# Head reads summed by 0/1 matrices in four column quarters of TensorE, with one product behind them

## The edit

A read is now the moving operand, 512 tokens at once, and the stationary one is a 0/1 matrix of 32 columns (`pick`) that sums each head's eight rows. Two reads share a quarter of the array and of the bank: the first of them writes its 16 rows and zeros beside them, the second adds its own. `SLOTS` puts consecutive reads into different quarters, and the value rows of the weights are permuted to match. When all eight are in, VectorE adds the direct term to the bank (`sum_heads`, new) and TensorE applies the output weights once (`attend_out` in place of `attend_direct`). Six read buffers replace four. The packed weights lose 8 x 128 columns and gain 64. The program orders of all four engines are new; below is what they are around the recurrence.

```diff
-READS = 4
+READS = 6
+
+SLOTS = (0, 2, 1, 3, 4, 6, 5, 7)
+PICKED = 2 * HEADS
...
-    ("attend", (("out_b", P), ("out_w_rep", HD * P), ("out_w", P))),
+    ("attend", (("out_b", P), ("pick", 2 * PICKED), ("out_w", P))),
...
+            def sum_heads(a):
+                dve.wait_ge(attended, HD * (a + 1))
+                dve.wait_ge(direct_ready, a + 1)
+                nc.vector.tensor_tensor(direct[a % 2][:], y1_bank[:], direct[a % 2][:], ALU.add).then_inc(heads_summed, 1)
+
...
-                for j in range(NT):
-                    ins = nc.tensor.matmul(y1_bank[:, tile(j)], read[:, e % READS, tile(j)], out_w_rep_sb[:, e, :],
-                                           start=(e == 0 and j == 0), stop=False, skip_group_check=True)
-                ins.then_inc(attended, 1)
-
-            def attend_direct(a):
-                pe.wait_ge(direct_ready, a + 1)
-                for j in range(NT):
-                    ins = nc.tensor.matmul(y1_bank[:, tile(j)], direct[a % 2][:, tile(j)], out_w_sb[:],
-                                           start=False, stop=(j == NT - 1), skip_group_check=True)
-                ins.then_inc(y1_ready, 1)
+                slot = SLOTS[e]
+                nc.tensor.matmul(y1_bank[slot // 2 * PICKED:(slot // 2 + 1) * PICKED, :], pick_sb[:, slot % 2, :],
+                                 read[:, (HD * a + e) % READS, :], start=(slot % 2 == 0), stop=(slot % 2 == 1),
+                                 skip_group_check=True).then_inc(attended, 1)
+
+            def attend_out(a):
+                pe.wait_ge(heads_summed, a + 1)
+                per_tile(y1_bank, direct[a % 2], lambda j: out_w_sb).then_inc(y1_ready, 1)
...
-    out_rep = np.broadcast_to(out_t.reshape(HEADS, 1, HD, P), (HEADS, HD, HD, P)).reshape(P, HD, P)
-    of_values = np.arange(P).reshape(HEADS, HD).T.reshape(-1)
+    of_values = np.arange(P).reshape(HEADS, HD).T[np.argsort(SLOTS)].reshape(-1)
     rows_of = np.zeros((2, HD // 2, HEADS, HD, HEADS), np.float32)
     for e in range(HD):
-        rows_of[:, e % (HD // 2), :, e, :] = np.eye(HEADS, dtype=np.float32)
+        rows_of[:, SLOTS[e] % (HD // 2), :, e, :] = np.eye(HEADS, dtype=np.float32)
+    pick = np.zeros((P, 2, 2, HEADS), np.float32)
+    for n in range(2):
+        pick[:, n, n, :] = np.kron(np.eye(HEADS, dtype=np.float32), np.ones((HD, 1), np.float32))
```

More of the change, by code:

```diff
@@ L339, in read_state @@
                     pool.wait_ge(attended, HD * a + e + 1 - READS)
-                nc.gpsimd.tensor_tensor(read[:, e % READS, :], state[:, e % STATES, :], query[:, a * T:(a + 1) * T],
+                nc.gpsimd.tensor_tensor(read[:, (HD * a + e) % READS, :], state[:, e % STATES, :], query[:, a * T:(a + 1) * T],
                                         ALU.mult).then_inc(read_ready_pool, 1)
@@ L619, in _ @@
             first_high(0)
+            cast_rows(0)
             first_high(1)
@@ L658, in _ @@
             norm_out(0, 1)
+            move_x1(1)
             silu(0, 0)
-            move_x1(1)
             silu(0, 1)
+            silu(0, 2)
+            silu(0, 3)
             high_product(0, 0)
-            silu(0, 2)
+            round_weights(2)
+            norm_out(1, 1)
             high_product(0, 1)
-            silu(0, 3)
-            norm_out(1, 1)
             move_x2(1)
@@ L887, in read_state @@
                     dve.wait_ge(attended, HD * a + e + 1 - READS)
-                nc.vector.tensor_tensor(read[:, e % READS, :], state[:, e % STATES, :], query[:, a * T:(a + 1) * T],
+                nc.vector.tensor_tensor(read[:, (HD * a + e) % READS, :], state[:, e % STATES, :], query[:, a * T:(a + 1) * T],
                                         ALU.mult).then_inc(read_ready, 1)
@@ L1047, in _ @@
             read_state(0, 0)
+            read_state(0, 1)
+            read_state(0, 2)
             scan(0, 3)
             low_values(0, 1)
+            read_state(0, 3)
             route_on(0)
-            read_state(0, 1)
             scan(0, 4)
+            scan(0, 5)
             route_on(1)
-            read_state(0, 2)
+            read_state(0, 4)
+            read_state(0, 5)
+            scan(0, 6)
+            scan(0, 7)
+            read_state(0, 6)
+            read_state(0, 7)
+            direct_product(0)
+            value_steps(1)
             route_on(2)
-            read_state(0, 3)
-            value_steps(1)
+            sum_heads(0)
             route_on(3)
-            read_state(0, 4)
-            scan(0, 5)
             low_values(1, 0)
-            scan(0, 6)
+            low_values(1, 1)
+            norm_sum(0, 0)
             route_on(4)
-            scan(0, 7)
-            read_state(0, 5)
+            norm_stats(0, 0)
             route_on(5)
-            read_state(0, 6)
-            direct_product(0)
-            read_state(0, 7)
+            norm_moments(0, 0)
+            route_on(6)
+            norm_varied(0, 0)
+            route_on(7)
             scan(1, 0)
+            norm_shift(0, 0)
             scan(1, 1)
[L1072 to L1078, removed]
             read_state(1, 0)
             scan(1, 2)
-            norm_shift(0, 0)
-            value_steps(2)
             scan(1, 3)
-            read_state(1, 1)
-            read_state(1, 3)
-            scan(1, 4)
             norm_sum(1, 0)
@@ L1090, in _ @@
             norm_varied(1, 0)
+            read_state(1, 1)
+            read_state(1, 3)
+            norm_shift(1, 0)
+            value_steps(2)
+            scan(1, 4)
             scan(1, 5)
-            norm_shift(1, 0)
+            read_state(1, 4)
             scan(1, 6)
+            read_state(1, 6)
+            mask_gram(0)
             scan(1, 7)
-            read_state(1, 4)
             direct_product(1)
+            residual_of_metric(0)
             low_values(2, 0)
-            read_state(1, 6)
-            scan(2, 0)
-            mask_gram(0)
-            read_state(1, 7)
+            low_values(2, 1)
+            norm_sum(2, 0)
+            read_state(1, 7)
+            norm_stats(2, 0)
+            norm_moments(2, 0)
+            sum_heads(1)
+            norm_varied(2, 0)
+            scan(2, 0)
+            norm_shift(2, 0)
+            norm_sum(0, 1)
+            top_remainder()
+            norm_stats(0, 1)
+            norm_moments(0, 1)
+            norm_varied(0, 1)
+            rounding_flag()
+            direct_product(2)
+            low_x3(0)
+            norm_shift(0, 1)
+            read_state(2, 0)
             scan(2, 1)
-            read_state(2, 0)
-            residual_of_metric(0)
             scan(2, 2)
             read_state(2, 1)
[L1107 to L1125, removed]
             product(0, 0)
-            product(0, 1)
             norm_sum(1, 1)
@@ L1131, in _ @@
             norm_varied(1, 1)
-            scan(2, 5)
+            product(0, 1)
+            value_steps(3)
             norm_shift(1, 1)
+            scan(2, 3)
+            scan(2, 4)
             product(0, 2)
-            scan(2, 6)
             product(0, 3)
-            scan(2, 7)
             low_product(0, 2)
             low_product(0, 3)
-            direct_product(3)
+            scan(2, 5)
+            read_state(2, 3)
+            scan(2, 6)
+            mask_gram(1)
+            read_state(2, 4)
@@ L1154, in _ @@
             norm_varied(2, 1)
+            direct_product(3)
+            norm_sum(0, 2)
+            low_gelu(0, 1, 3)
             norm_shift(2, 1)
-            norm_sum(0, 2)
-            read_state(3, 1)
-            low_values(3, 1)
+            scan(3, 1)
+            scan(3, 2)
             norm_stats(0, 2)
             norm_moments(0, 2)
+            read_state(3, 1)
+            norm_varied(0, 2)
+            scan(3, 3)
             low_x3(1)
-            norm_varied(0, 2)
-            scan(3, 2)
@@ L1164, in _ @@
             norm_out(0, 2)
+            read_state(3, 2)
+            read_state(3, 3)
             low_gelu(0, 2, 2)
             low_gelu(0, 2, 3)
-            scan(3, 3)
-            product(1, 0)
-            read_state(3, 2)
+            scan(3, 4)
+            scan(3, 5)
             norm_sum(3, 0)
-            product(1, 1)
-            product(1, 2)
             norm_sum(1, 2)
             norm_stats(1, 2)
+            norm_moments(1, 2)
+            norm_varied(1, 2)
+            product(1, 0)
@@ L1175, in _ @@
+            product(1, 1)
+            norm_out(1, 2)
+            product(1, 2)
+            product(1, 3)
             low_product(1, 2)
-            product(1, 3)
-            norm_moments(1, 2)
-            read_state(3, 3)
-            norm_varied(1, 2)
             low_product(1, 3)
-            scan(3, 4)
-            norm_out(1, 2)
+            scan(3, 6)
+            read_state(3, 4)
+            read_state(3, 5)
+            read_state(3, 6)
+            scan(3, 7)
+            read_state(3, 7)
@@ L1573, in without_weights @@
                 attend(0, 0)
+                attend(0, 1)
+                attend(0, 2)
+                project_metric()
```

(150 more changed lines are left out.)

163 lines of the change are left out of this document (74 added, 89 removed).

## What the kernel has to compute

```python
def _L0_attn_ref(x, key_w, key_b, vq_w, out_w, out_b):
    vq = x @ vq_w.T
    v, q = jnp.split(vq, 2, axis=-1)
    k = jax.nn.sigmoid(x @ key_w.T + key_b)
    k, v = k.reshape(n, t, H, D), v.reshape(n, t, H, D)      # H = 16, D = 8
    upd = (1.0 - k)[..., :, None] * v[..., None, :]
    decay = k[..., :, None]
    _, kv = jax.lax.associative_scan(combine, (decay, upd), axis=1)
    qh = q.reshape(n, t, H, D)
    h = jnp.einsum('nthd,nthde->nthe', qh, kv).reshape(n, t, HID)
    return h @ out_w.T + out_b

x = layernorm(x + L0_attn(x))     # the recurrence
x = layernorm(x + L0_ffn(x))      # one expert of eight, 128x128
x = layernorm(x + L1_attn(x))     # linear attention through a metric
x = layernorm(x + L1_ffn(x))      # gated MLP, 128 -> 512 -> 512 -> 512 -> 128
```

## The kernel as it stood

| | before |
|---|---|
| time, median of 3 | 192.94 us (192.36 to 193.81) |
| profiled execution, span | 191.6 us |
| TensorE busy | 173.9 us (91%), 957 matmuls |
| VectorE busy | 143.6 us (75%) |
| ScalarE busy | 125.0 us (65%) |
| GpSimd busy | 69.9 us (36%) |
| mean granted TensorE clock | 0.987 |

### One profiled run, no edit

How to read it: one execution, slowest core, us unless ns; L and a number is a source line. 1 busy time by engine, 2 the same in 40 slices (tenths; PEclk the granted TensorE clock), 3 DMA queues, 4 the chain that set the end, 5 groups by cost and what they waited for, 6 DMA issues and landing times. The chain is left out here.

```text
span 191.6 us, 2901 instructions
## 1 busy us (share of the span) xinstructions
PE 173.9 (91%) x957; PEld 138.4 (72%) x957; DVE 143.6 (75%) x371; ACT 125.0 (65%) x207; POOL 69.9 (36%) x65
## 2 busy tenths in 40 slices
PE   7779796999999999999999999999899999999940
PEld 7447483768977788898888899877678785586930
DVE  0699999999999997679979986767480674813561
ACT  3895924964838588648886561476886579885720
POOL 1020002650330572525173650352457245375520
PEclk9999999999999999999999999999999999999995
DMA  4879400210000001000000000000001000001102
GB/s 118 255 188 422 202 2 12 71 55 3 0 0 0 5 14 41 0 0 3 0 0 2 3 0 0 0 0 3 0 2 56 5 0 0 0 18 37 55 3 58
DMA packets 6704, 7.83 MB, mean 41 GB/s; under 512 B 544, under 2 KB 5664, under 8 KB 6432
## 3 DMA queue, kind: packets, MB, share of 16 engines
q1 hardware_dynamic: 6688, 7.63, 12.3%
HBM read 6.58 MB, written 1.05 MB: 40 GB/s over the span
## 5 line engine op out<-in xcount | busy, mean ns | idle before, releaser
L878 DVE TENSOR_TENSOR_SCAN state<-rep_bank,keep 128x256 f32<-128x256 f32 x62 | 38.6, 671 | 0.0
L347 POOL TENSOR_TENSOR rstd<-varied,power 128x4 f32<-128x4 f32 x15 | 16.0, 1065 | 57.1 <-DVE varied L937 57.1
L1335 PEld LDWEIGHTS y_bank<-attend_pack,read 128*128 128x128 f32 x256 | 31.4, 192 | 4.5 <-issue 2.6
L1335 PE MATMUL y_bank<-attend_pack,read 128*128 128x128 f32 x256 | 32.8, 276 | 0.7 <-DVE read L888 0.3
L585 ACT ACTIVATE hid_even_high<-c_bank,scales_pack 128x512 fp32r<-128x512 f32 x15 | 10.3, 690 | 17.8 <-PE c_bank L1430 17.8
L356 POOL TENSOR_TENSOR hid_odd_low<-hid,hid_odd_high 128x512 fp32r<-128x512 f32 x12 | 15.9, 1323 | 15.2 <-ACT hid L591 15.1
L591 ACT ACTIVATE hid<-c_bank,scales_pack 128x512 f32<-128x512 f32 x31 | 21.2, 685 | 0.0
L888 DVE TENSOR_TENSOR read<-state,query 128x512 f32<-128x512 f32 x28 | 20.7, 750 | 0.0
L1430 PE MATMUL c_bank<-hid_even_high,hidden_rounded 128*128 128x512 f32 x64 | 19.2, 411 | 0.5 <-ACT gate L574 0.5
L1430 PE MATMUL c_bank<-hid_even_low,hidden_rounded 128*128 128x512 f32 x64 | 18.7, 398 | 0.0
L1430 PE MATMUL c_bank<-hid_odd_low,hidden_rounded 128*128 128x512 f32 (+1 forms) x64 | 18.1, 391 | 0.4 <-DVE hid_odd_low L1033 0.4
(11 more groups left out here) (195 smaller groups left out, 362.0 us busy)
## 6 DMA issues: line engine op xcount, KB each, us to landing
hidden_pack<-hidden SPq DMA_DIRECT2D x2, 1024.0 KB, 10.1
xt<-x_tok SPq DMA_DIRECT2D x4, 256.0 KB, 2.7
xT_lent<-x_chan SPq DMA_DIRECT2D x3, 256.0 KB, 4.8
mlp_pack<-mlp SPq DMA_DIRECT2D x1, 768.0 KB, 7.1
out<-xT_lent SPq DMA_DIRECT2D x3, 256.0 KB, 2.3
attend_pack<-attend SPq DMA_DIRECT2D x1, 640.0 KB, 4.5
metric_pack<-metric SPq DMA_DIRECT2D x1, 448.0 KB, 5.7
xT_lent<-x_chan SPq DMA_DIRECT2D x2, 128.0 KB, 2.6
```

The source lines that it names most:

```text
L347: nc.gpsimd.tensor_tensor(rstd[n][:], varied[n][:], power[:], ALU.pow).then_inc(ln_rstd[n], 1)
L878: ins = nc.vector.tensor_tensor_scan(state[:, e % STATES, at], rep_bank[e % 2][:, at], keep[:, a * T + s * SEQ:a * T + (s + 1) * SEQ], 0.0 ...
L1335: ins = nc.tensor.matmul(y1_bank[:, tile(j)], read[:, e % READS, tile(j)], out_w_rep_sb[:, e, :], start=(e == 0 and j == 0), stop=False, s ...
```

## A guess before measuring

TensorE was taken to bound the middle of the run, VectorE the time before 60 us. Reads save 10 us, bunches give back 2; of the 8, 5.5 us count, giving 187.4 us, range 183.0 to 192.0.

## Measured

The edit cost 6.6% of the run time.

| | before | after |
|---|---|---|
| time, median of 4 | 193.05 us (192.36 to 193.81) | 205.65 us (204.21 to 207.19) |
| ratio | | 1.0664, 95% interval 1.0602 to 1.0726 |
| profiled execution, span | 191.6 us | 204.0 us |
| TensorE busy | 173.9 us | 174.1 us |
| VectorE busy | 143.6 us | 156.9 us |

What follows compares the result with a forecast made beforehand.

Steps and rivals of the forecast that it cites:

- TensorE saves 10 us on the reads, less 2 us for entering and leaving a bunch: Reads of the heads on TensorE: 22 of 32 save 0.45 us each, 10 us; entering and leaving may give back 2.
- 0.45 us saved by a read in a bunch: On TensorE, about ten bunches for 32 reads, so 22 reads save 0.45 us each through neighbours in different array quarters.
- TensorE bounds the middle of the run, so that its saving counts: From 80 to 120 us TensorE is busy throughout at full clock, VectorE close behind at 17.3 to 17.4 of 20 us.
- 5.5 of 8 us: Whole run: 5.5 us of the 8 counted, as VectorE sets the pace before 60 us and takes back about half there.
- The new orders let the MLP start some us sooner, and TensorE works through a shorter list: VectorE puts group 0's norms ahead of three scans and two reads; the MLP starts some us sooner, TensorE's list is shorter.
- The four additions cost 3 us of VectorE: VectorE gets four additions of a whole bank, each like a read product of 0.75 us, 3 us in all.
- Slower by over 1%: Outcome for the whole kernel, chance 0.10; within 1% had 0.10 and faster by over 1% had 0.80.
- reads that don't overlap: On TensorE, new products of 1.05 us taken one behind the other save nothing against old reads of 1.03 us.
- additions longer than foreseen: VectorE's four whole-bank additions taking more than the foreseen 0.75 us each, 3 us in all.

## Afterwards

### Why the prediction was wrong

The main cause: the new program orders lay VectorE's instructions beside GpSimd's long subtractions (128x512 elements, about 1.29 us each). Of the instructions that fall there 19 are held up, each until 0.02 to 0.55 us after the end of a GpSimd instruction, and TensorE waits for the results. The kernel went from 193.05 to 205.65 us; with GpSimd's 28 subtractions cut to an eighth of their columns the changed kernel took 192.04 us and the kernel before 193.65 us, so that the 12.6 us are gone. But that cut also brings GpSimd's results sooner. For 5.4 of the 12.6 us the holding up alone is shown, by a kernel with all its work in which GpSimd waits at five places until the normalization beside it is written: it took 200.29 us, VectorE's busy time fell from 156.9 to 150.3 us, and TensorE's wait in front of the transposes of the normalized rows fell from 5.6 to 1.1 us (0.3 in the kernel before). The other 7.2 us were not taken apart: for them there is the run with short subtractions, which cannot tell holding up from lateness. Held-up instructions take 16.0 us too long in the changed kernel, 9.3 in the one with the five waits, and 6.3 in the kernel before.

How the two engines come to hold each other up, no run shows; how long it takes, the traces do. Four normalizations of 334 ns each at their shortest took 3.05 us beside two subtractions of 2.55 us, and 1.11 us once they stood clear of them. It goes in the other direction too: a GpSimd subtraction, about 1.29 us elsewhere, took 3.45 us beside four VectorE instructions with two SBUF inputs each.

Point by point:

- *TensorE saves 10 us on the reads, less 2 us for entering and leaving a bunch.* Right in kind and too low in size. The reads' busy time fell from 32.8 to 20.4 us, and four in a row took 1.84 us, 0.46 us each, where three of the old ones took 2.6 us, 0.87 each. Both terms of the sum were estimates of mine. The first, 0.45 us saved by a read in a bunch, stood on no row of before; in its place the runs showed 0.46 us a read in the bunch of four and 0.92 us where the reads mostly stood alone. In that bunch neighbours run at once: the eight instructions of the four reads started two by two, at 105.06, 105.52, 105.95 and 106.37 us, the two of a pair 0.01 us apart. The second, 2 us for entering and leaving, no run shows: what was measured is the fall of the reads' busy time by 12.4 us, and how much entering and leaving cost stays open.
- *TensorE bounds the middle of the run, so that its saving counts.* This step failed. It was read from the kernel before, where TensorE was busy 20 of 20 us from 80 to 120 us. The new orders put seven more half scans, of one sequence of 256 tokens each (4.2 us), and three more reads (3.1 us, of which 1.0 is holding up) between the first and the second MLP, and VectorE was then busy 38.8 of the 41.8 us there (29.0 of 33.7 before). Even with GpSimd out of the way, exchanging the old reads for the new on the new orders gave 4.5 us (196.49 to 192.04), and the whole change 1.6 us (193.65 to 192.04), where the prediction counted 5.5 of 8 us; with GpSimd's whole work the exchange of the reads gave 1.9 us (207.50 to 205.65).
- *The new orders let the MLP start some us sooner, and TensorE works through a shorter list.* It started 2.0 us sooner (58.40 to 56.43 us), though a second trace of the same program up to there has 58.04. But the second MLP started 6.2 us later (92.08 to 98.23). The orders with the old reads took 207.50 us: 14.2 us lost by the orders alone. With short subtractions they lose only 2.8 us (196.49 against 193.65). The difference, 11.4 us, is what the orders, with the old reads, lose through GpSimd's long subtractions. This is the step that cost the forecast: the sum had no term for it, as it took every VectorE instruction at its duration before. The rows of before already showed normalizations with a mean of 464 ns against a shortest of 316, which is the same stall at a smaller size.
- *The four additions cost 3 us of VectorE.* They measured 2.7 us, and 0.7 us of waiting in front of them. The size was right.
- *Slower by over 1% was given a chance of 0.10.* The time came out slower, and neither by reads that don't overlap (0.46 us each in the bunch of four) nor by additions longer than foreseen (2.7 us).

The clock is a smaller part, and it comes behind the waits. In the trace after, it is at 0.50 from 58 to 60 us and from 112 to 114 us, each time behind a stretch in which TensorE stood idle for VectorE (it was busy 0.87 of 2 us from 54 to 56 us and 0.55 from 108 to 110). The windows, two microseconds each:

```profile
54.00:56.00 2.00, 0.87 (x3) 0.30 (x3) 1.86 (x11) 1.19 (x3) 0.70 (x1) 1.00 0.00 0
56.00:58.00 2.00, 1.57 (x4) 1.29 (x5) 2.00 (x5) 1.43 (x4) 0.30 (x1) 0.66 0.00 0
58.00:60.00 2.00, 2.00 (x8) 1.62 (x7) 2.00 (x4) 0.22 (x1) 0.44 (x1) 0.50 0.00 0
60.00:62.00 2.00, 1.79 (x12) 1.35 (x12) 0.76 (x3) 1.75 (x3) 1.21 (x1) 0.98 0.00 0
...
108.00:110.00 2.00, 0.55 (x2) 0.28 (x2) 2.00 (x4) 0.63 (x2) 1.64 (x2) 1.00 0.00 0
110.00:112.00 2.00, 2.00 (x11) 1.70 (x11) 1.54 (x3) 1.22 (x3) 0.00 (x0) 0.82 0.00 0
112.00:114.00 2.00, 2.00 (x8) 1.73 (x7) 1.91 (x4) 1.52 (x3) 0.00 (x0) 0.50 0.00 0
114.00:116.00 2.00, 2.00 (x11) 1.72 (x10) 2.00 (x4) 1.18 (x2) 0.00 (x0) 0.83 0.00 0
```

What is missing from 1.00 in these windows adds up to 1.7 us in each of the two places. So the low clock costs at most about 3.4 of the 12.6 us, by this estimate. Of the changed kernel's four executions the one with the highest mean clock (0.984) took 204.21 us and the one with the lowest (0.966) 207.19 us. So executions with different clocks lie 3 us apart, and the best of them, at about the clock of the kernel before (0.987), is still 11 us above it. The kernel with the five waits ran its profiled execution at 0.970 and was faster all the same.

What stays open: what the new reads cost or save on orders made for them and kept clear of GpSimd. On the orders of before they took 203.28 us, but with 7.0 us in which VectorE stood still in front of the additions, whose places I chose.

### What to carry to other kernels

Before crediting a saving on the busiest engine, ask what the new order puts onto the second busiest in the same stretch, and beside which GpSimd instructions its SBUF-to-SBUF work will fall (all 19 held-up instructions here had their inputs and their output in SBUF). A group whose mean lies well above its shortest instruction (464 to 316 ns before, 695 to 334 ns after) may be held up by another engine; look which GpSimd rows lie beside its long instructions. A reordering can more than double this without changing any instruction (6.3 to 16.0 us here). What it costs depends on the path: in the kernel before, short subtractions took 5.5 us off VectorE's busy time and nothing off the whole, as TensorE was full. A wait that lets the short instruction go first can be worth more than the delay: here five waits gave 5.4 us.

### What the runs showed of the hardware

A VectorE instruction beside a GpSimd one can take about as long as the GpSimd instruction itself: a `shift` of 128x4 elements, 151 ns in the mean before, took 1.23 us beside a subtraction of 1.37 us. The timeline of both engines in the kernel after:

```profile
65.46 1.37 POOL L355 TENSOR_TENSOR hid_even_low<-hid,hid_even_high 128x512 fp32r<-128x512 f32 x1
65.62 1.23 DVE L952 SCALAR_TENSOR_TENSOR shift<-moments,rstd 128x4 f32<-128x4 f32 x1
66.78 2.42 DVE L887 TENSOR_TENSOR_SCAN state<-rep_bank,keep 128x256 f32<-128x256 f32 x4
```

The scans, which read one of their inputs from PSUM, kept 669 to 673 ns in the mean in every kernel (in the kernel after, the 18 that lay over 0.1 us beside a GpSimd instruction took 657 to 692 ns, the other 44 took 656 to 691), and normalizations with no GpSimd instruction beside them 0.32 to 0.35 us. Mostly it was VectorE that paid, and GpSimd's subtractions kept about 1.29 us. But it can be the other way round: in the kernel with the five waits two subtractions took 1.7 and 1.8 us, and one took 3.45 us beside four VectorE instructions in a row. And two fp32 instructions for one 32-column read cost 0.46 us in the bunch of four and 0.92 us when the reads mostly stood alone.
